# Moving row normalisations from VectorE to ScalarE and reordering four stages of a two-layer cross-attention and mixture-of-experts kernel

**Trace summary.** The page is one execution under the profiler, slowest core; times in us unless marked ns, Lnnn a source line. Parts: engine busy times, 40 slices in busy tenths (PEclk is TensorE's granted clock), DMA queues, the critical chain, the costliest instruction groups (busy, mean ns, idle before and its releaser), DMA issues.

```text
span 367.3 us, 6683 instructions
## 1 busy us (share of the span) xinstructions
PE 317.2 (86%) x2027; PEld 226.8 (62%) x2027; DVE 230.1 (63%) x697; ACT 177.6 (48%) x353; POOL 154.9 (42%) x218
## 2 busy tenths in 40 slices
PE   2985799898899999667999999999989999999910
PEld 2664555693353434455878888889767777777600
DVE  7559576548636756998776887956445634333624
ACT  2584545626444453625466556553334555555400
POOL 6479163400001414370210017156076777777670
PEclk9998799969999999976999999956559999999965
DMA  7889994000000000000000001001223233334424
GB/s 199 168 176 286 416 414 174 0 3 0 0 0 3 1 0 2 0 0 2 1 2 0 2 3 44 16 15 45 58 54 87 73 99 94 92 97 100 163 83 169
DMA packets 30797, 28.83 MB, mean 78 GB/s; under 512 B 8949, under 2 KB 27433, under 8 KB 30761
## 3 DMA queue, kind: packets, MB, share of 16 engines
q1 hardware_dynamic: 27643, 22.87, 22.0%
q0 software_dynamic: 2560, 5.28, 3.9%
q10 hardware_dynamic: 558, 0.25, 0.3%
HBM read 12.48 MB, written 15.91 MB: 77 GB/s over the span
## 4 chain that ended last, share of the span: by engine, by line
PE 47%; DVE 11%; issue 6%; DMA 3%; POOL 3%; ACT 2%; SPq 0%; POOLq 0%; DVEq 0%; ACTq 0%
PE bank L1176 7%; PE bank L1179 5%; PE bank L1073 4%; PE bank L1187 4%; PE bank L941 3%; PE bank L957 3%; DVE mx L1913 3%; PE bank L1191 2%; PE bank L1169 2%; PE bank L1053 2%; PE bank L1043 2%; PE bank L1038 2%; PE bank L975 2%; DVE dn L1857 2%; PE bank L964 2%
## 5 line engine op out<-in xcount | busy, mean ns | idle before, releaser
L707 POOL DMA_INDIRECT zd<-y_out,go_to x48 | 48.4, 1009 | 18.2 <-issue 12.7
L537 POOL TENSOR_SCALAR var_eps<-mom 128x4 f32<-128x4 f32 x16 | 3.7, 230 | 85.2 <-DVE mom L1592 85.1
L698 POOL DMA_INDIRECT xd<-xw,slot x32 | 32.3, 1010 | 14.4 <-issue 8.8
L1840 DVE TENSOR_TENSOR gh<-bank,hid 128x512 f32<-128x512 f32 x32 | 21.9, 688 | 22.2 <-ACT hid L1399 22.0
L1399 ACT ACTIVATE hid<-bank,vcols 128x512 f32<-128x512 f32 x32 | 21.8, 689 | 28.7 <-PE bank L941 28.3
L1176 PE MATMUL bank<-xgT,f_now 128*128 128x128 f32 x192 | 33.7, 301 | 1.0 <-ACT xgT L1507 1.0
L1073 PE MATMUL bank<-v,room_a 128*128 128x18 f32 x256 | 33.7, 276 | 0.0
L1073 PEld LDWEIGHTS bank<-v,room_a 128*128 128x128 f32 x256 | 33.1, 209 | 0.0
L1176 PEld LDWEIGHTS bank<-xgT,f_now 128*128 128x128 f32 x192 | 26.9, 202 | 4.3 <-issue 1.6
L1913 DVE TENSOR_REDUCE mx<-bank 128x16 f32<-128x1232 f32 x16 | 23.0, 1435 | 8.7 <-PE bank L1043 8.6
L2083 DVE COPY f_now<-f_w 128x640 f32 x24 | 12.0, 502 | 24.0 <-PE bank L1191 21.1
(11 more groups left out here) (258 smaller groups left out, 752.4 us busy)
## 6 DMA issues: line engine op xcount, KB each, us to landing
xd<-xw SPq DMA_DIRECT2D x2, 4680.0 KB, 22.5
xg<-xd SPq DMA_DIRECT2D x48, 65.0 KB, 1.9
zt<-zd SPq DMA_DIRECT2D x4, 512.0 KB, 4.4
f_w<-in_L_ffn_W SPq DMA_DIRECT2D x2, 768.0 KB, 7.1
x<-in_x SPq DMA_DIRECT2D x4, 256.0 KB, 5.4
out<-x SPq DMA_DIRECT2D x4, 256.0 KB, 2.3
we<-in_L_ffn_We SPq DMA_DIRECT2D x3, 256.0 KB
zd<-y_out,go_to POOLq DMA_INDIRECT x48, 2.5
```

The costliest lines, as they stand in the source:

```text
L698: pool.indirect_dma_start(xd[r][:, :], bass.IndirectOffsetOnAxis(ap=slot[:, g, c:c + 1], axis=0), xw[:, g % 2, i, t, :], None, bounds_chec ...
L707: pool.indirect_dma_start(zd[:, :], bass.IndirectOffsetOnAxis(ap=go_to[:, p, i:i + 1], axis=0), y_out[:, p % RING, i, :], None, bounds_che ...
L1840: v.tensor_tensor(gh[:, e % 4, :], bank[2 + e % 2][:], hid[:, e % 2, :], ALU.mult).then_inc(gh_done, 1)
```

**Timings so far.**

| | before |
|---|---|
| median of three runs | 373.5 us |
| profiled execution's own time | 369.07 us |
| its span in the trace | 367.3 us |
| PE busy | 317.2 us (86%) |
| DVE busy | 230.1 us (63%) |
| ACT busy | 177.6 us (48%) |
| POOL busy | 154.9 us (42%) |

**Task.**

```python
x = x + L0_xattn(layernorm(x), ctx)       # one head, masked softmax
x = x + L0_ffn(layernorm(x))              # see below
x = x + L1_xattn(layernorm(x), ctx)       # 16 heads of 8 features
x = x + L1_ffn(layernorm(x))              # 8 experts, top 2, silu(x W1) * (x W3) @ W2

# L0_ffn: sigmoid encoder 128->256, 256->64, a tanh router, top 2 of 8 experts
# (64->128->64), then
spikes = sigmoid(mixed @ c2s_W + c2s_b)
decoded = sigmoid(spikes @ dec_W + dec_b)
result = layernorm(decoded) * ln_g + ln_b
```

**Modification.** Front: the statistics of a group's rows are taken one step later, `ln_apply` of the third group goes ahead of `cont_low(0)`, PE transposes the next group ahead of `to_continuous`, ACT copies it ahead of `cont_high` and calls a sigmoid on one element ahead of time, GpSimd splits the weights around its scalings, and the values of the second attention (`v1`) are computed and copied later.

Middle: the normalisations of groups 2 and 3 ahead of the second attention, and that of the last decoded group, are computed by ACT instead of DVE, with a shift that GpSimd prepares. The first score matrices are also reordered against the last decoder.

Choices: `choose1(g, 0)` and `choose1(g, 1)` become three parts, spread over three attention steps.

End: the results of groups 0 and 1 are loaded and summed three steps earlier, and the last pair's results go to other PSUM banks, with the pair before it finished first.

```diff
@@ sync
             for p in range(PAIRS):
                 load_pair(p)
-            load_results(0)
-            load_results(1)
+                if p == PAIRS - 5:
+                    load_results(0)
+                if p == PAIRS - 4:
+                    load_results(1)
@@ gpsimd
+                if g == G - 1:
+                    pool.tensor_scalar(shift2[:], mom2[:, :, 0], -1.0, None, ALU.mult).then_inc(lo_eps, 1)
+                    pool.wait_ge(lo_rstd, G)
+                    pool.wait_ge(lo_eps, G + 1)
+                    pool.tensor_tensor(shift2[:], shift2[:], rstd2[:], ALU.mult).then_inc(lo_rstd, 1)
...
             for b in range(B - GH_SLOTS, B):
-                if b == B - GH_SLOTS + 4:
-                    ln_scale(LN_C + 2, 2)
+                if b == B - GH_SLOTS + 3:
+                    add_bias(G - 1)
+                    ln_scale(LN_C + 2, 2, shifted=4)
                     decoded_scale(G - 1)
-                    add_bias(G - 1)
@@ tensor
-                to_continuous(k - 1)
                 if k < G:
                     ln_transpose(LN_B + k)
+                to_continuous(k - 1)
...
             scores1(0)
-            pe.wait_ge(oS_done, G)
+            spikes(G - 1)
             ln_transpose(LN_C + 1, 4)
-            spikes(G - 1)
-            queries1(1, 4)
             decode(G - 1)
             scores1(1)
-            pe.wait_ge(q1_done, 2)
+            queries1(1, 6)
             pe.wait_ge(dc_done, G)
             weights_T(0, 0)
             last_weights_T(0, 0)
+            pe.wait_ge(q1_done, 2)
...
             def step(p, second=lambda: None, third=lambda: None):
+                if p == PAIRS - 1:
+                    results_pair(p - 1)
                 if p < PAIRS:
...
-                if p >= 1:
+                if p >= 1 and p != PAIRS - 1:
                     results_pair(p - 1)
@@ scalar
+            fn(scratch[:], vcols[0:1, 0:1], ACT.Sigmoid)
...
+            def last_decoded():
+
+                act_e.wait_ge(lo_rstd, G + 1)
+                act_e.wait_ge(dg_done, G - 1)
+                for t in range(TPG):
+                    fn(dn[:, t, :], dc[:, t, :], ACT.Identity, bias=shift2[:, t:t + 1],
+                       scale=rstd2[:, t:t + 1]).then_inc(dn_done, 1)
...
+                elif b == 0:
+                    attention1(b, after_exp=lambda: queries_copy(1, 6))
+                elif b == 2:
+                    attention1(b)
+                    ln_apply(LN_C + 2, 2, 2, 4)
+                    last_decoded()
+                elif b == 5:
+                    attention1(b)
+                    ln_apply(LN_C + 3, 3, 3, 5)
@@ vector
+            ln_apply(LN_B + 2, 2, 2)
             cont_low(0)
-            ln_apply(LN_B + 2, 2, 2)
...
             ln_apply(LN_C + 1, 1, 1)
-            decoded_apply(G - 2)
...
-            attention1(0, after_add=third_group)
-            attention1(1, after_add=third_rows)
-            attention1(2, after_add=lambda: add_decoded(G - 1))
-            attention1(3, after_add=lambda: stats2_of(G - 1, 1))
-            attention1(4, after_add=lambda: ln_apply(LN_C + G - 1, G - 1, G - 1))
+            attention1(0, after_add=third_sum)
+            attention1(1, after_add=third_stats)
+            attention1(2)
+            attention1(3, after_add=lambda: add_decoded(G - 1))
+            attention1(4, after_add=lambda: stats2_of(G - 1, 2))
...
                 if j == 0 and i >= 2:
-                    attention1(b, lambda: logits1_copy(i - 2), last=lambda: choose1(i - 2, 0))
+                    attention1(b, lambda: logits1_copy(i - 2), last=lambda: choose_early(i - 2))
                 elif j == 1 and i >= 2:
-                    attention1(b, last=lambda: choose1(i - 2, 1))
+                    attention1(b, last=lambda: choose_next(i - 2))
+                elif j == 2 and i >= 2:
+                    attention1(b, after_add=lambda: ln_moments_of(i + (LN_D - 1), 0, 0), last=lambda: choose_late(i - 2))
...
-                if p >= PAIRS - 2:
-                    combine(p - PAIRS + 2)
+                if p in (PAIRS - 5, PAIRS - 4):
+                    combine(p - PAIRS + 5)
```

More of the change, by code:

```diff
@@ L201, in xattn_ffn_program @@
         rstd2 = sb("rstd2", [P, TPG])
+        scratch = sb("scratch", [1, 1])
+        shift2 = sb("shift2", [P, TPG])
         lg = sb("lg", [P, B, E])
@@ L596, in _, with split_weights @@
             pool.wait_ge(ld_f0, 16 * N_F0)
-            flat = lambda w: w[:].rearrange("p a b -> p (a b)")
-            for i, (whole, hi, lo) in enumerate(((flat(r_w1), r_w1_hi[:], r_w1_lo[:]), (we1[:], we1_hi[:], we1_lo[:]))):
+            def split_weights(i, whole, hi, lo):
                 pool.tensor_copy(hi, whole).then_inc(w0_split, 1)
@@ L601, in _ @@
                 pool.tensor_tensor(lo, whole, hi.bitcast(F32), ALU.subtract).then_inc(w0_split, 1)
-            for g in range(1, G):
-                ln_scale(LN_B + g, g)
+            split_weights(0, r_w1[:].rearrange("p a b -> p (a b)"), r_w1_hi[:], r_w1_lo[:])
+            ln_scale(LN_B + 1, 1)
+            split_weights(1, we1[:], we1_hi[:], we1_lo[:])
             pool.memset(esel[0:32, :], 1.0).then_inc(c_esel, 1)
@@ L612, in _ @@
                                pattern=[[-1, E * P]], channel_multiplier=P).then_inc(c_esel, 1)
+            for g in range(2, G):
+                ln_scale(LN_B + g, g)
             def key_block(b):
@@ L662, in _ @@
             pool.wait_ge(y_ps, G * E)
+            pool.wait_ge(ln_applied, (LN_C + 2) * TPG)
             for b in range(B - GH_SLOTS, B):
-                if b == B - GH_SLOTS + 4:
-                    ln_scale(LN_C + 2, 2)
+                if b == B - GH_SLOTS + 3:
+                    add_bias(G - 1)
+                    ln_scale(LN_C + 2, 2, shifted=4)
                     decoded_scale(G - 1)
-                    add_bias(G - 1)
                 key_block(b)
@@ L671, in _ @@
                 if g == G - 1:
-                    ln_scale(LN_C + G - 1, G - 1)
+                    ln_scale(LN_C + G - 1, G - 1, shifted=5)
                 pool.wait_ge(ln_applied, (LN_C + g + 1) * TPG)
@@ L718, in _ @@
             name_rows(1)
-            ln_scale(LN_D, 0, 0, G)
-            ln_scale(LN_D + 1, 0, 0, G + 1)
+            ln_scale(LN_D, 0, 0, G + 2)
+            ln_scale(LN_D + 1, 0, 0, G + 3)
             scatter(0)
-            ln_scale(LN_D + 2, 0, 0, G + 2)
+            ln_scale(LN_D + 2, 0, 0, G + 4)
             name_rows(2)
@@ L930, in _ @@
                     expert_bias()
+                if k == G:
+                    v1_of(1)
                 router_hidden(k - 1)
@@ L933, in _ @@
                     keys1()
-                if k >= 3:
-                    v1_of(k - 3)
+                if k == 3:
+                    v1_of(0)
             def hidden0(g, e):
@@ L1001, in _ @@
             v1_of(3)
-            pe.wait_ge(v1_even, G)
-            pe.wait_ge(v1_odd, G)
-            pe.wait_ge(v1_b, G)
+            pe.wait_ge(v1_even, G - 1)
+            pe.wait_ge(v1_odd, G - 1)
+            pe.wait_ge(v1_b, G - 1)
             pe.wait_ge(lg_done, G)
@@ L1020, in _ @@
                         pe.wait_ge(gT_done, transposes(1))
+                    if g == 0 and e == 3:
+                        pe.wait_ge(v1_even, G)
+                        pe.wait_ge(v1_odd, G)
+                        pe.wait_ge(v1_b, G)
                     if g and e == 3:
@@ L1184, in results_pair @@
                 pe.wait_ge(act_done, p + 1)
-                since(pe, y_done, p, 0)
+                since(pe, y_done, p if p < PAIRS - 1 else p - 1, 0)
+                to = (bank[2][:, 0:D], bank[3][:, 0:D]) if p < PAIRS - 1 else (bank[5][:, 0:D], bank[6][:, 0:D])
                 for i in range(2):
-                    mm(bank[2 + i][:, 0:D], act[:, p % 2, P * i:P * (i + 1)],
+                    mm(to[i], act[:, p % 2, P * i:P * (i + 1)],
                        f_now[:, p % WRING, i, W2_AT:W2_AT + D], start=True, stop=False, skip_group_check=True)
@@ L1190, in results_pair @@
                     rows = slice(M0 * i, M0 * (i + 1))
-                    last = mm(bank[2 + i][:, 0:D], act[rows, p % 2, 2 * P:3 * P],
+                    last = mm(to[i], act[rows, p % 2, 2 * P:3 * P],
                               f_now[rows, p % WRING, i, W2_END:FW], start=False, stop=True, skip_group_check=True)
@@ L1280, in ln_copy, with ln_apply @@
                 nc.scalar.copy(xnT[:], bank[bk][:]).then_inc(xnT_done, 1)
-            def ln_apply(n, g, s):
-                act_e.wait_ge(ln_shift, 2 * n)
+            def ln_apply(n, g, s, shifted):
+                act_e.wait_ge(ln_shift, 2 * shifted)
                 act_e.wait_ge(xnT_ps, n)
@@ L1317, in _ @@
             k0_copy(2)
-            ln_apply(LN_A + 1, 1, 1)
+            ln_apply(LN_A + 1, 1, 1, 1)
             for k in range(1, G):
@@ L1323, in _ @@
                 if k + 1 < G:
-                    ln_apply(LN_A + k + 1, k + 1, k + 1)
+                    ln_apply(LN_A + k + 1, k + 1, k + 1, k + 1)
```

(91 more changed lines are left out.)

**Outcome.** The kernel now needs 2.6% less time.

The changed kernel took 362.53 us (median of four runs, 362.08 to 363.33 us). The kernel before took 372.49 us beside it (371.33 to 380.52 us). The ratio is 0.974 with a 95% interval of 0.969 to 0.979, so the change made the kernel faster by 2.6%. The kernel before varies from execution to execution: over all the runs made beside the experiments it took between 366.47 and 382.85 us, and its profiled execution was one of the quicker ones, so the two traces differ by 5.7 us only (spans of 367.3 and 361.6 us).

What follows compares the result with a forecast made beforehand. The prediction took PE, the busiest engine, as the measure and sized its idle time in each place. Middle 5.5, front 1.5, end 1 and choices 0 sum to 8 us, from 373.5 to 365.5 us, range 359 to 372.

Steps and rivals of the forecast that it cites:

- 5.5 us of it to the middle: Handover from the first layer's second feed-forward part to the attention steps: moving normalisations from DVE to ScalarE wins 5.5 us.
- 1.5 us to the front: Front: reordering may fill 1.5 us of the time PE stands idle.
- PE's idle time between 80 and 100 us: Front: PE is idle for 2.55 us in this stretch, of which reordering may fill 1.5 us.
- DVE holds PE up there: Middle: PE is busy only 15.45 and 16.63 us of two 20 us stretches, so at most 7.9 us can be won.
- 2.6, 3.1 and about 1 us less about 1: Middle: third group's rows, last decoded group, last group's row normalisation, less a wait on ScalarE; leaves 5.5 us.
- the allowance of 1 us for ACT standing in line: Middle: a wait of about 1 us on ScalarE, which now stands in line for the statistics, taken off the gain.
- counted as nothing: Choices in three parts: no gain, as PE is busy 19.64 of 20 us and may wait for the later scan.
- forecast at 1 us: End: with earlier sums two scatters lose 0.46 us each; slightly longer steps around the sums eat part; 1 us.
- that they run beside DVE's sums: End: a scatter running beside DVE's sums takes 1.43 us, a later one 0.97 us.
- that scatters alone set the pace there: End: GpSimd's scatters set the pace, so shorter scatters save time; 1 us counted.

**Why the time was forecast right and its parts were not.**

The forecast was 365.5 us, faster by 8 us, and 362.53 us was measured, a ratio of 0.974. So the direction and the range were right and the size was near. But the forecast gave 5.5 us of it to the middle and 1.5 us to the front, and the runs show it the other way round. That the total came out near is luck: a front sized too small and a middle that does not last made up for each other.

**The main cause is the front.** With the front of the change alone, the kernel took 362.2 us (three executions at 360.7 to 362.5 us, one at 376.4 us), a ratio of 0.976 (0.964 to 0.987), as good as the whole change. With the middle alone it took 377.2 us, a ratio of 1.019. In the traces of the whole change, the first expert product comes 5.3 us earlier (79.0 instead of 84.3 us), and that is all but 0.5 us of what the spans differ by (5.7 us).

**Most of the gain goes with PE's granted clock.** Averaged over an execution, the clock was 0.912 to 0.926 in eleven of the twelve executions of the three kernels with the whole front (0.880 in the one of 376.4 us). It was 0.869 to 0.911 in the 42 executions of the kernel before and of those with no front or a part of it. Its mean is 0.919 in the changed kernel and 0.891 in the kernel before, beside the experiments; that is about 58 us against 81 us of half clock. The span times the mean clock hardly changed: 329.6 to 335.5 us before, 329.7 to 332.0 us after, and 327.3 to 329.7 us with the front alone. So of the 10 us measured, most goes with less half clock, and with the front alone about 3 us lie outside it. This is a bound on the clock's part, for half clock costs nothing where PE is not waited for: the stretch from the last expert product to the fourth row maximum took 27.4 us in the four kernels traced without the middle, at mean clocks of 0.77 to 0.85. How the front brings less half clock, no run shows.

**The front was sized too small, at 1.5 us.** The step that failed was to read what can be won from PE's idle time between 80 and 100 us. In the trace of the kernel before, the loss lay earlier and was mostly not idle time. PE waits 1.13 us at 71 us for the last low half of the router's input, and from 72.4 to 79.2 us its granted clock is 0.50. PE counts as busy all through, but does half the work: about 3 us are lost there and stand in no wait. How much half clock follows that wait is partly chance. It was 6.8 us there, 3.4 us with the middle alone, and none in the changed kernel with the old order of the values, though the wait was the same. In the timelines of these three:

```profile
71.09 0.50 PE L824 MATMUL bank<-cont,r_w_hi 128*128 128x512 f32 x1 [1.13 <-DVE cont L1756]
```

```profile
75.66 0.50 PE L832 MATMUL bank<-cont,r_w_hi 128*128 128x512 f32 x1 [1.12 <-DVE cont L1779]
```

```profile
70.68 0.50 PE L836 MATMUL bank<-cont,r_w_hi 128*128 128x512 f32 x1 [1.13 <-DVE cont L1802]
```

The change puts the projection of the second value tile into this wait, and the copies of the fourth tile behind the first expert product. Where no half clock fell between the last low half and the first product, that stage took 10.7 us in the old order (with a useless product in the wait, and with the old order put back) and 9.4 us in the new one, so the order is worth 1.3 us at its place. In time it is worth more, but not by itself. With the old order put back, the changed kernel took 368.6 us, 6.1 us more, at a lower clock in all of ten executions; with the new order alone the kernel before took 373.1 us, beside 372.7 us, and gained nothing. Nor does the order keep the clock up with certainty: with the order of the values alone, and with the front alone, a half clock still came between 70 and 81 us. The other reorderings of the front show little at their place. With the front alone the fourth low half came 4.8 us earlier than in the kernel before, but three other kernels with these reorderings reached it only 0.4 to 1.4 us earlier, at 68.9 to 69.9 us; most of the 4.8 us is chance.

**The middle wins more at its place than forecast, and gives it back.** The step that DVE holds PE up there, and that ACT can take the work over, was right. In the kernel before PE waits for DVE, which has yet to subtract the row maxima (`room_c`):

```profile
157.52 1.08 PE L1038 MATMUL bank<-hide,ident_h 128*128 128x308 bf16 x4 [2.33 <-DVE room_c L1918]
166.64 1.21 PE L1038 MATMUL bank<-hide,ident_h 128*128 128x308 bf16 x4 [2.70 <-DVE room_c L1918]
```

With the last normalisations on ACT these waits are gone, and the stretch from the last expert product to the fourth row maximum fell from 27.4 to 19.9 us, 7.6 us against the 5.5 forecast (whose terms, 2.6, 3.1 and about 1 us less about 1, make 5.7). It did so with the middle alone, with front and middle, and with the whole change. What failed was the allowance of 1 us for ACT standing in line. In the changed kernel ACT normalises rows at the end of the third and of the sixth attention step, until 157.9 and 177.0 us, and just then PE's transposes of these rows begin, after waits of 1.28 and 0.90 us for which the timeline names no releaser:

```profile
157.99 0.63 PE L776 MATMUL bank<-ident,xn 128*128 128x128 f32 x4 [1.28 <-issue]
177.08 0.63 PE L776 MATMUL bank<-ident,xn 128*128 128x128 f32 x4 [0.90 <-issue]
```

A stretch of half clock comes after the second one, from 183 to 186 us. By the eighth row maximum 3.1 us are returned, and 4.5 us are left. Then 4.0 us are lost in the first pairs of the last mixture, a loss for which the forecast had no term: in the kernel before, PE's clock comes back at 273.8 us, just behind the second pair's gated product (273.5 us). In the changed kernel that product comes at 264.6 us, but the clock only at 271.6 us, so the step to the third one takes 7.43 us instead of 4.97 us:

```profile
264.60 0.56 DVE L2151 TENSOR_TENSOR act<-bank,sil 128x384 f32<-128x384 f32 x1 [2.77 <-PE bank L1196]
272.03 0.56 DVE L2151 TENSOR_TENSOR act<-bank,sil 128x384 f32<-128x384 f32 x1 [1.45 <-PE bank L1196]
```

This is the timeline of the changed kernel. The two waits of DVE and the half clock are seen; why the clock stays down so long there is open. One kernel with front and middle but without the choices and the end got its clock back at about 263.8 us and lost nothing in the pairs, while the middle alone lost 3.6 us. So the loss comes in three of the four traces with the middle and in none of the four without it, and the choices are not needed for it.

**The choices were rightly counted as nothing.** Front and middle without the new choices and the new end took 361.3 us, and the whole change 362.5 us; PE was already busy for over 19 us of 20 there.

**The end was forecast at 1 us and won nothing.** The size was right for the scatters: the two of 1.43 us now take 0.97 us. Its reason, that they run beside DVE's sums, is not borne out. In the kernel before a scatter that lies wholly within the second sums (348.21 to 350.39 us) takes 0.97 us, and in the changed kernel the scatters beside the earlier sums (331.2 to 336.7 us) take 0.97 us each. The two long ones run where `out` begins to be stored, at 347.33 and 350.42 us; whether that is why is not tested. From the timeline of the kernel before:

```profile
348.46 0.97 POOL L707 DMA_INDIRECT zd<-y_out,go_to  x1 [0.30 <-issue]
349.81 1.43 POOL L707 DMA_INDIRECT zd<-y_out,go_to  x1 [0.38 <-issue]
```

What failed in the outcome was the other half of the step, that scatters alone set the pace there. Since PE now finishes the results of the pair before first, the last pair's gated product comes 5.1 us after the one before it, instead of 3.1 us, and counted from the fourth gated product its results are ready about 1 us later. The last scatters, which followed one another at 0.3 to 0.4 us, now wait 1.16 us for these results. From the fourth gated product to the last sums it is 78.8 us, and was 78.9 us.

**What to carry to other kernels.**

Read the granted clock beside the busy time before sizing a wait: a stretch in which PE is busy at half clock, and is waited for, costs half its length and shows up in no list of waits. Compare the mean granted clock of several executions before explaining a difference by one trace: here the same wait of 1.1 us was followed by 6.8, 3.4 and 0 us of half clock in three traces. When work is moved off the engine that is waited for, look at once at who waits for the engine that takes it over. Here one part of the change did the work of the whole, and runs of each part alone showed it, since what the middle won at its place was lost again further on.

**What was not expected of the hardware.**

In the trace with a single useless product of about 1 us on PE, everything behind it came 3.0 us earlier or more, as PE's clock stayed at 2.4 GHz (granted 1.00) where it had fallen to 1.2 GHz (0.50) for 6.8 us in the kernel before. That the product kept it up is not shown, for the fall is not certain: in the changed kernel a wait of 0.97 us at 72 us was followed by no fall, nor was one of 1.13 us at 71 us when the old order of the values was put back. The Trainium skill, "TensorE: Matmul & The Clock Gate", section "What's actually happening", gives these two levels and none between them. The trace agrees: the stretches show 0.50 and 1.00, and other values only where both fall into one.

The clock also falls when PE has hardly waited: with front and middle it fell at 229.7 us, and in the kernel before at 239.6 us, each time after 20 us in which PE was busy for all but about 0.4 us. In the changed kernel it fell at 237.4 us, when PE had been busy for 18.75 of the 20 us before, and stayed down for 34 us, its longest stretch.

Four tiles of the last decoded group's normalisation took 3.06 us on DVE in the kernel before, and 1.64 us on ACT in the changed one:

```profile
157.80 1.64 ACT L1494 ACTIVATE dn<-dc,shift,rstd 128x128 f32<-128x128 f32 x4
```
